# Cross attention with a second, key-stationary score matmul instead of turning the probabilities

### Which function is being tuned?

```python
Q = (q @ Wq + b_q).reshape(B, Tq, H, DH)
K = (k @ Wk + b_k).reshape(B, Tk, H, DH)
V = (v @ Wv + b_v).reshape(B, Tk, H, DH)
scores = jnp.einsum('bthd,bshd->bhts', Q, K) / jnp.sqrt(jnp.float32(DH))
P = jax.nn.softmax(scores, axis=-1)
out = jnp.einsum('bhts,bshd->bthd', P, V).reshape(B, Tq, D)
return out @ Wo + b_o
```

### What was edited?

The scores are computed twice. The first matmul is as before, and VectorE takes its row maxima, 24 heads ahead. The negated maxima of a batch are turned, split into a high and a low part, and passed through DRAM into two more contraction rows of the packed queries; the packed keys have ones in those rows. A second matmul, with 125 keys as weights and two heads of 112 queries as the moving side, then gives the scores less their maxima with the keys on the partitions, 24 blocks per batch. ScalarE writes the exponentials of two blocks at a time, 125 x 448, straight into the layout that the weighing needs. The turns and copies of the probabilities are gone. The values have columns of ones in the upper half of each head's 32, so the weighing gives the row sums beside the outputs; VectorE moves them across with a shuffle, takes the reciprocal of 128 x 448 and multiplies. The value bias moves from GpSimd to VectorE, the row-sum inverses' widening, turning and copying are gone. The packed keys and queries have three buffers instead of two, preparation runs three batches ahead, and the loop over pairs of batches is written out as 20 bodies (-3 to 16) of eight slots each.

```diff
+    RING = 3
+    SLOTS = GROUPS
+    HEADS_AHEAD = 24
+    BLOCK = PER_GROUP * T
+    UNITS_B = CC * GROUPS // 2
+    UNITS_Q = UNITS_B // QUADS
+    ST_BANKS = 3
...
+        def item_batch(b, k):
+            return b + 1 if k == MAXT else b + 3
+        def is_batch(b):
...
+        def heads_of(b, j):
+            first = H * b + HEADS_AHEAD + 2 * j
+            return [n for n in (first, first + 1) if 0 <= n < H * B]
...
+            return j in ITEMS and is_batch(item_batch(b, j))
         @block.sync
         def _(sp):
-            def load_ctx(b, p):
...
+            def load_packs(r):
+                p = r % RING
+                wait(sp, turned_filled, UNITS_B * (r - RING + 1))
+                sp.wait_ge(k_stored, 16 * (r + 1))
                 for blk, part in enumerate((0, 0, 1)):
                     sp.dma_start(k_pack[blk * GR:(blk + 1) * GR, p, :, 0:S].bitcast(F32),
-                                 k_dram[p, part].rearrange("(g r) s -> r g s", r=GR)).then_inc(packed[p], 16)
-                wait(sp, q_stored, 16 * (b + 1))
+                                 k_dram[r % 2, part].rearrange("(g r) s -> r g s", r=GR)).then_inc(packed[p], 16)
+                sp.wait_ge(q_stored, 16 * (r + 1))
                 for blk, part in enumerate((0, 1, 0)):
...
+            def pass_max(r):
+                sp.wait_ge(low_ready, LOW_NO[r, MAXT] + 1)
+                if r >= 1:
+                    sp.wait_ge(turned_filled, UNITS_B * (r - 1) + 1)
+                sp.dma_start(m_dram.rearrange("s h t -> h s t"), m_parts[:].bitcast(F32)).then_inc(m_stored, 16)
+                sp.wait_ge(m_stored, 16 * (r + 1))
+                sp.dma_start(q_pack[PACK:PACK + MAX_ROWS, r % RING].rearrange("s g a t -> s (g a t)").bitcast(F32),
+                             m_dram.rearrange("s h t -> s (h t)")).then_inc(m_packed, 16)
+            def body(b):
+                if is_batch(b + 2):
+                    load_packs(b + 2)
+                if is_batch(b + 3):
+                    store_ctxT(b + 3)
+                if is_batch(b + 5):
+                    load_ctx(b + 5)
+                if is_batch(b + 3):
+                    store_k(b + 3)
+                if is_batch(b + 1):
+                    pass_max(b + 1)
+                if is_batch(b + 3):
+                    store_q(b + 3)
+            bodies(body)
+            for p in range(RING):
+                sp.wait_ge(ctxT_stored[p], 16 * len(range(p, B, RING)))
         @block.gpsimd
...
+                pool.memset(k_pack[PACK:PACK + MAX_ROWS, p].bitcast(F32), 1.0).then_inc(pack_cleared, 1)
+            pool.wait_ge(pack_cleared, 3 * RING)
+            pool.memset(v_sb[:], 1.0).then_inc(cleared, 1)
...
-            def exp_head(b, p, h):
-                n = H * b + h
-                wait(act, rowmax_ready, n + 1)
-                wait(act, probsT_ready, n - 3)
-                if h == 0:
-                    wait(act, denom_inverted, b - 1)
-                act.activation(probs[:, h % 4], score_bank(h), ACT.Exp, bias=neg_max[:, p, h:h + 1],
-                               accum_out=denom[:, p, h:h + 1]).then_inc(probs_ready, 1)
...
-            def widen_inverses(b):
-                wait(act, denom_inverted, b + 1)
-                wait(act, inv_filled, b)
-                act.activation(inv_wide[:], bcast(inv_denom[:].unsqueeze(2), [T, H, HR]), ACT.Copy).then_inc(inv_wide_ready, 1)
-            def copy_inverses(b):
-                wait(act, inv_filled, b + 1)
-                wait(act, attn_normed, b)
-                act.activation(inv_rows[:].rearrange("p g t -> p (g t)"), psum[:, PREP_BANK, 0:OUT_TILES * T], ACT.Copy).then_inc(inv_copied, 1)
...
+            def exp_unit(b, u):
+                n = UNITS_B * b + u
+                act.wait_ge(turned_filled, n + 1)
+                wait(act, pv_done, n // UNITS_Q - 1)
+                act.activation(probsT[:, n // UNITS_Q % 2, n % UNITS_Q], turned_bank(n), ACT.Exp).then_inc(exp_ready, 1)
+            def body(b):
+                for j in range(SLOTS):
+                    if item_of(b, j - 1):
+                        if b == FIRST_BODY and j - 1 == K0:
+                            scale_queries()
+                        copy_item(item_batch(b, j - 1), j - 1)
+                    if is_batch(b):
+                        for u in ((3 * j - 1) // 2, (3 * j + 1) // 2) if j % 2 else (3 * j // 2,):
+                            exp_unit(b, u)
+            bodies(body)
         @block.vector
         def _(dve):
...
+            def row_max(n):
+                r, h = n // H, n % H
+                if h == 0 and r >= 2:
+                    dve.wait_ge(prep_filled, ITEM_NO[r - 2, MAXT] + 1)
+                dve.wait_ge(scores_ready, n + 1)
+                dve.tensor_reduce(neg_max[:, r % 2, h:h + 1], score_bank(n)[:, 0:S], AX, ALU.max, negate=True).then_inc(rowmax_ready, 1)
+            def add_bv(r, c):
+                dve.wait_ge(v_filled, CC * r + c + 1)
+                wait(dve, pv_done, QUADS * (r - 1))
+                dve.tensor_tensor(v_sb[:, r % 2, c, :, 0:DH], psum[0:SK, VALUE_BANK, 0:D].rearrange("s (h d) -> s h d", h=H),
+                                  bv_rows[:].rearrange("s (h d) -> s h d", h=H), ALU.add).then_inc(v_ready, 1)
             def norm_attn(b):
-                wait(dve, pv_done, PV_GROUPS * (b + 1))
-                wait(dve, inv_copied, b + 1)
+                out = psum[:, OUT_BANK, 0:OUT_TILES * T]
+                dve.wait_ge(pv_done, QUADS * (b + 1))
+                dve.stream_shuffle(denom[:], out, [DH + i % DH for i in range(HR)]).then_inc(norm_step, 1)
+                dve.wait_ge(norm_step, 2 * b + 1)
+                dve.reciprocal(inv_denom[:], denom[:]).then_inc(norm_step, 1)
+                dve.wait_ge(norm_step, 2 * b + 2)
                 wait(dve, wo_filled, b)
-                dve.tensor_tensor(attnT[:].rearrange("p g t -> p (g t)"), psum[:, OUT_BANK, 0:OUT_TILES * T], inv_rows[:].rearrange("p g t -> p (g t)"),
-                                  ALU.mult).then_inc(attn_normed, 1)
+                dve.tensor_tensor(attnT[:].rearrange("p g t -> p (g t)"), out, inv_denom[:], ALU.mult).then_inc(attn_normed, 1)
...
+            def body(b):
+                for j in range(SLOTS):
+                    if j == 0 and is_batch(b):
+                        add_bv(b, CC - 1)
+                    heads = heads_of(b, j)
+                    for n in heads[0:1]:
+                        row_max(n)
+                    if item_of(b, j - 1) and j - 1 in LOW_OF:
+                        low_part(item_batch(b, j - 1), j - 1)
+                    for n in heads[1:2]:
+                        row_max(n)
+                    if j == 1 and is_batch(b - 1):
                         norm_attn(b - 1)
-                    if PREP_AT.get(h - 1) in LOW_OF and has_batch(b, 2):
-                        low_part(b + 2, PREP_AT[h - 1])
-                    if (n := ahead(b, p, h, TURN_AHEAD)) and n[2] in DVE_COPIES:
-                        copy_probsT(*n)
-                    if h == PROJECT_AT + 1 and has_batch(b, -1):
+                    if j == PROJECT_AT + 1 and is_batch(b - 1):
                         add_residual(b - 1)
...
+            def scores(n):
+                r, h = n // H, n % H
                 if h == 0:
-                    pe.wait_ge(packed[p], 8 * PACK_DMAS * (b - p) + 16 * PACK_DMAS)
-                wait(pe, probs_ready, H * b + h - LAST_USE[h] + 1)
-                pe.matmul(psum[0:T, SCORE_BANK[h], 0:SE], q_pack[:, p, h // PER_GROUP, h % PER_GROUP], k_pack[:, p, h // PER_GROUP],
+                    pe.wait_ge(packed[r % RING], 16 * PACK_DMAS * (r // RING + 1))
...
-            def probs_transposed(b, p, h):
-                wait(pe, probs_ready, H * b + h + 1)
-                wait_probsT_copied(pe, b, h - 2)
-                for c in range(CC):
-                    ins = pe.transpose(probsT_bank(h)[:, c * T:(c + 1) * T], probs[:, h % 4, c * SK:(c + 1) * SK], ident[0:T, 0:T])
-                ins.then_inc(probsT_ready, 1)
...
+            def turned_scores(b, blk):
+                n = UNITS_B * b + blk // 2
+                g, c = blk // CC, blk % CC
+                rows = slice(0, PACK + MAX_ROWS)
+                if blk == 0:
+                    pe.wait_ge(m_packed, 16 * (b + 1))
+                if blk % 2 == 0:
+                    wait(pe, exp_ready, n - ST_BANKS + 1)
+                ins = pe.matmul(turned_bank(n)[:, blk % 2 * BLOCK:(blk % 2 + 1) * BLOCK], k_pack[rows, b % RING, g, c * SK:(c + 1) * SK],
+                                q_pack[rows, b % RING, g].rearrange("p a t -> p (a t)"), start=True, stop=True)
+                if blk % 2:
+                    ins.then_inc(turned_filled, 1)
+            def weigh_values(b, quad):
+                pe.wait_ge(exp_ready, UNITS_B * b + UNITS_Q * (quad + 1))
+                if quad == 0:
                     wait(pe, attn_normed, b)
-                    wait(pe, v_ready, CC * (b + 1))
```

(186 more changed lines are left out.)

270 lines of the change are left out of this document (88 added, 182 removed).

### Where does the old version spend its time?

One profiled execution on the slowest core, in us unless ns is written; L12 is line 12 of the kernel. 1 busy time (PEld: TensorE's weight loads), 2 busy tenths in 40 slices (PEclk: granted clock), 3 DMA queues, 4 the chain that ended last, 5 costly groups with the idle time before them and its releaser, 6 DMA issues. The chain is left out here.

```text
span 1040.4 us, 21260 instructions
## 1 busy us (share of the span) xinstructions
PE 897.1 (86%) x6459; PEld 690.4 (66%) x6459; DVE 586.6 (56%) x1488; ACT 433.5 (42%) x1389; POOL 296.9 (29%) x455
## 2 busy tenths in 40 slices
PE   3699999998899998759999999999618999999996
PEld 1477777777777776325365679999606777777774
DVE  2266666666666666488852113333225877878762
ACT  1376666776776766300101112222103444544452
POOL 6111112111111110200017200000045777776652
PEclk9999999999999999889999999999957999999998
DMA  7675554555556440877001006887732222222200
GB/s 180 171 165 140 147 136 126 141 139 132 148 145 142 122 100 2 329 267 172 1 7 35 24 6 219 277 274 253 260 86 73 65 85 73 77 68 83 67 5 14
DMA packets 103514, 128.92 MB, mean 124 GB/s; under 512 B 34666, under 2 KB 82188, under 8 KB 103344
## 3 DMA queue, kind: packets, MB, share of 16 engines
q1 hardware_dynamic: 99568, 122.90, 41.3%
q0 software_dynamic: 3072, 5.06, 1.9%
q10 hardware_dynamic: 816, 0.26, 0.1%
HBM read 91.12 MB, written 39.36 MB: 125 GB/s over the span
## 5 line engine op out<-in xcount | busy, mean ns | idle before, releaser
L445 DVE TENSOR_REDUCE neg_max<-psum 112x1 f32<-112x375 f32 x256 | 138.9, 544 | 109.6 <-PE psum L549 108.1
L369 ACT ACTIVATE probs<-psum,neg_max 112x375 f32<-112x375 f32 x256 | 148.6, 580 | 104.7 <-DVE neg_max L445 102.4
L556 PE MATMUL psum<-ident,probs 112*125 112x112 f32 x768 | 129.3, 277 | 14.3 <-ACT probsT L376 11.4
L556 PEld LDWEIGHTS psum<-ident,probs 112*125 112x125 f32 x768 | 115.3, 189 | 29.9 <-ACT probs L369 15.2
L549 PE MATMUL psum<-k_pack,q_pack 128*112 128x376 f32 x256 | 115.3, 451 | 3.0 <-DMA q_pack<-q_parts_dram 3.0
L1462 POOL TENSOR_TENSOR x_less<-x3n,bd_rows 112x256 f32<-112x256 f32 x128 | 95.5, 781 | 4.2 <-DVE x3n L1667 4.2
L303 POOL TENSOR_TENSOR v_sb<-v_sb,bv_rows 125x256 f32<-125x256 f32 x48 | 35.1, 731 | 207.1 <-ACT v_sb L361 207.1
L1425 POOL DMA_INDIRECT expert_rows<-expert_results,slot x32 | 33.9, 1058 | 185.6 <-issue 185.6
L451 DVE COPY probsT<-psum 125x336 f32<-125x336 f32 x160 | 79.8, 499 | 4.9 <-PE psum L556 4.7
L1537 ACT ACTIVATE diff<-diff 112x256 f32<-112x256 f32 x128 | 51.8, 407 | 72.3 <-DVE diff L1674 72.3
L861 ACT ACTIVATE gated<-psum_b 128x448 f32<-128x448 f32 x32 | 17.4, 544 | 146.4 <-PE psum_b L1182 146.4
(11 more groups left out here) (279 smaller groups left out, 1852.7 us busy)
## 6 DMA issues: line engine op xcount, KB each, us to landing
k_pack<-k_parts_dram SPq DMA_DIRECT2D x48, 375.0 KB, 5.7
k_parts_dram<-k_parts SPq DMA_DIRECT2D x16, 750.0 KB, 3.8
w1e<-in_L_ffn_ew SPq DMA_DIRECT2D x20, 512.0 KB, 4.2
w3e<-in_L_ffn_ew SPq DMA_DIRECT2D x20, 512.0 KB, 5.1
w2e<-in_L_ffn_ew SPq DMA_DIRECT2D x20, 512.0 KB, 5.9
ctx_sb<-in_ctx SPq DMA_DIRECT2D x16, 375.0 KB
ctxT_dram<-ctxT SPq DMA_DIRECT2D x16, 375.0 KB, 5.6
ctxT_c<-ctxT_dram SPq DMA_DIRECT2D x16, 375.0 KB, 3.1
```

What stands on the lines that cost most here:

```text
L369: act.activation(probs[:, h % 4], score_bank(h), ACT.Exp, bias=neg_max[:, p, h:h + 1], accum_out=denom[:, p, h:h + 1]).then_inc(probs_read ...
L445: dve.tensor_reduce(neg_max[:, p, h:h + 1], score_bank(h), AX, ALU.max, negate=True).then_inc(rowmax_ready, 1)
L556: ins = pe.transpose(probsT_bank(h)[:, c * T:(c + 1) * T], probs[:, h % 4, c * SK:(c + 1) * SK], ident[0:T, 0:T])
```

### How long did it take before?

| what | value |
|---|---|
| time before, median of 3 | 1042.18 us (1042.17 to 1045.69) |
| profiled execution | 1042.25 us, span 1040.4 us |
| mean granted TensorE clock | 0.964 |
| first score matmul of the attention (L549) | 40.71 us |
| last output projection of the attention starts (L591) | 416.4 us |
| 52 to 234 us: TensorE, VectorE, ScalarE busy | 167.03, 119.71, 127.08 us of 182.00 |
| the same stretch: granted clock, DMA share | 0.99, 0.57 |
| 104 to 204 us, ScalarE: exponential L369, its row-sum read | 581 ns, 206 ns |
| 104 to 204 us, VectorE: low key part L439, low query part L435 (two per batch of each), bn_stats L49, residual L468 | 605, 329, 417, 414 ns |
| 104 to 204 us, VectorE: normalising multiply L462, 128x448 | 614 ns |
| keys, four matmuls (L533), start to the next start | 127.87 to 128.86 us |
| projection, eight matmuls (L591), start to the next start | 129.64 to 131.46 us |
| weighing of four heads, 24 matmuls (L570), start to the next start | 131.46 to 132.17 us |
| query projection, eight matmuls (L529), start to the next start | 137.84 to 138.67 us |
| queries of batch 0 computed (L529) | from 25.77 us |

### What happened to the run time?

The kernel now needs 6.9% more time.

The changed kernel takes 1114.35 us (median of 4, 1111.46 to 1116.65) against 1042.18 us before. The ratio is 1.069, 95% interval 1.065 to 1.072, so it is slower by about 72 us.

The account below looks back on a forecast made before the run. TensorE bounds the attention before, VectorE's queue decides after: 18.5 + 5.9 = 24.4 us per body, taken as 23.9. Start about 70, bodies 311, end 57 us: attention ends at 438, 20 us later; kernel 1062 us, range 1026 to 1084.

Parts of the forecast that it names:

- TensorE's own sum: Attention, per batch: 5.1 and about 0.4 us removed, 3.7 us and one small turn added; falls from about 20 to 18.5 us.
- The reciprocal of 448 columns: VectorE's normalising chain: at 6.7 ns per column, about 3.1 us; with shuffle and multiply the chain lasts 4.5 us.
- the wait that it causes: TensorE reaches slot 2's weighing at about 5.2 us, normalising ends at 8.1; TensorE stands some 2.9 us.
- The queueing for VectorE's bias additions behind maxima: Slots 4 to 6 wait about 1.2 us for low parts and biases; slot 7's last values piece about 1.8 us.
- The body: One round of the attention loop: 18.5 us of TensorE work plus 5.9 of waits, 24.4 us, taken as 23.9.
- some waits may overlap: Reason given for taking the attention body as 23.9 us instead of the summed 24.4.
- The ends: Attention's start and finish: turned scores not until about 70 us; last three bodies and final normalising about 57 us.
- The thirteen full bodies: Steady part of the attention, between its two ends: 311 us.
- The last three bodies and the final normalising: End of the attention, bodies with less work: about 57 us, attention ending at 438 instead of about 418.
- The way to a faster end: If the reciprocal costs per column what other VectorE operations do: body about 21.5 us, kernel about 1025; faster by over 0.5%: 0.22.

### Why the direction was right and the size wrong

The forecast was 1062 us, in a range of 1026 to 1084; the kernel took 1114.35. Slower was right, and the loss of 20 us is 72. The main cause of the outcome is the reciprocal of 128 x 448 (2.95 us) that the change puts into VectorE's queue once per batch, together with the low TensorE clock that the wait for it brings. With a copy of the same shape in its place alone the kernel took 1040.7 us, the time of before, and one round of the loop, called a body, which serves one batch, took 22.4 us instead of 27.3.

**TensorE's own sum, the work of a batch without its waits, forecast to fall from about 20 to 18.5 us: the total was right, its terms partly by luck.** With the reciprocal replaced by a copy and the bias additions moved to the front of their slots, TensorE was busy 18.70 us per body at the full clock. Added up in that body from each start to the next start, as the forecast adds them, the sum is 18.2 us. Its 16 score matmuls and 24 turned blocks take 6.6 us, where the forecast has 4.0 and 3.7: two turned blocks took 0.22 us and not 0.30. The two keys items make up for most of it, with 1.46 and 1.34 us where they took 0.99 before.

**The reciprocal of 448 columns, forecast at 3.1 us from two narrow ones of 1 and 16 columns: right,** 2.95 us. The forecast put the wait that it causes at 2.9 us; TensorE stood 2.3 us. The Trainium skill, "VectorE: DVE Perf Modes", section "First, the fixed hardware budget", says that the reciprocal runs as an iterative divide in hardware with a repeat count of 8. The trace agrees in kind: 2953 ns against 394 ns for a copy of the same 128 x 448.

**The queueing for VectorE's bias additions behind maxima, forecast at about 1.8 us for the last values piece of a body and part of 1.2 us before it: right in kind, a little too large.** The last values piece waited 1.42 us. With the additions moved to the front of their slots alone the kernel took 1089.7 us, 25 less, and a body about 1.7 us less.

**The body, forecast at 24.4 us as TensorE's 18.5 us and 5.9 us of waits, and then taken as 23.9: this is the step that failed.** The body took 27.3 us. The sum priced every matmul behind the wait at the full clock. After 2.3 us of standing the granted clock was 0.50, the 1.2 GHz level, for over 5 us of busy work: a keys item (one half of a batch's key projection) took 2.84 instead of 1.53 us, a weighing of four heads' values 1.35 instead of 0.78. With five matmuls of no use in the wait, the weighing started no earlier, the clock stayed at 1.00, and the body took 24.7 us, close to the sum. So the missing term is 2.6 us of clock per body. Another 0.5 us was given away without a row, by the phrase that some waits may overlap. In that body TensorE stood 3.45 us beside the 2.3 us that were filled, 5.8 us in all against the 5.9 of the sum, so the discount had nothing behind it. The 0.3 us that are left between 24.4 and 24.7 lie in TensorE's busy time, 18.9 us without the added matmuls.

The Trainium skill, "TensorE: Matmul & The Clock Gate", section "HAM oscillation — how this bites in real kernels", describes waits in a loop that send the clock down in every round, there waits for DMA of about 3 to 5 us. The trace agrees, and for a shorter wait, of 2.3 us on VectorE: the clock reads 0.98, then 0.50, 0.50, 0.75 and 1.00 in successive stretches of one body.

**The ends.** The first of the new, turned score matmuls was forecast at about 70 us and came at 73.9 us. The thirteen full bodies were forecast at 311 us and took about 347 (73.9 to 420.7 us). The last three bodies and the final normalising were forecast at 57 us and took 67 (420.7 to 487.8 us), again with matmuls at the low clock: one projection took 3.38 us there, and 1.89 us at the full clock. The three differences, 4, 36 and 10 us, make the 50 us by which the attention ended later than forecast.

**The way to a faster end, a reciprocal as cheap per column as other operations, forecast at a body of 21.5 us and a kernel of 1025 us: too low.** With the copy in its place the body was 22.4 us and the kernel 1040.7 us. TensorE was busy 19.0 us of that body and stood 3.4, where the forecast had 18.5 and 3.0. The lead-in to the first normalising, 29 us longer than in the kernel before, ate the gain: the next twelve bodies gave back 12 us and the stretch from there to the next stage 20. Only with the bias additions moved as well, 20.6 us per body, does the kernel end ahead, at 1015.6 us (with outputs that are not divided). A reciprocal that leaves VectorE's queue and still gives right outputs was not tried, so that a finished kernel of this kind reaches that time is not shown. The lead-in was not varied either; its 30 us are read from the two traces. Part of it may be the clock: until 63 us the changed kernel's keys items took 2.84 to 2.87 us each, as they do at the low clock, where the kernel before had one of 1.53 us at 36 us. Why, and what it costs, stays open.

### What carries over to other kernels?

When a change lightens the engine that bounds a stage, walk through one round of the engine it leans on instead, in order of its queue: a single long operation there stops everyone who waits for the short ones behind it, and releasing its own result earlier does not help (with the multiply taken ahead of the reciprocal, the weighing no longer waited, the next score matmul did, and the body stayed at 27.3 us). Price a wait of TensorE with what the clock takes after it, which here was as much as the wait (2.6 us behind 2.3); work placed into the wait, even useless work, is the test. An operation's cost per column is to be taken from that operation, here 6.6 ns for the reciprocal (2953 ns over 448 columns) against 0.9 for a copy.

### What did the runs show of the hardware?

- A wait of TensorE of 2.3 us, at full clock before it, was enough to have the granted clock at 0.50 when work began again, in each full body from 128 to 407 us. With five float32 matmuls of 256 columns in the wait it stayed at 1.00.
- The length of the wait alone did not tell what the clock does. With the five matmuls in place, the clock fell behind a wait of 1.41 us in three bodies (the values piece behind it took 1.74 to 2.00 us), and behind the same wait in the body from 223.1 us it did not (1.13 us).
- Extra matmuls made a kernel faster: 1114.35 us without, 1078.87 us with five per body, 1087.93 us with seven.
- Between 26 and 65 us the granted clock reads 1.00 in the changed kernel, and yet the keys items there take 2.84 to 2.87 us, as they do at 0.50 later. The duration of a known matmul told the speed there, and the clock column did not.
- The shuffle of 128 x 448 out of PSUM took 659 ns, about as much as a multiply of that shape (624 ns).
